# Layers 0 and 1 of an adjacency network: turns written out and reordered, one power operation, aggregation with the resident transposed adjacency

## The edit

In both layers the hardware loop is replaced by turns written out (`unrolled`), and order and lags of the parts are new. In layer 0 the second inverse deviation comes from algebra: the variance of a normalised row is v / (v + eps), so both factors come from one power operation on eight columns; the residual with the normalised row is one operation with two per-row factors instead of four and an addition. The normalisation of the finished rows moves from VectorE to ScalarE. The weights are loaded from ScalarE's queue. In the recurrence, the first 64 steps each put one product of AT with a column of ones in place of one warming product, which gives the row sums. In layer 1 the loads, row sums, scaling and transposes of the adjacency are gone; AT is used as the stationary operand, the product comes out with rows on partitions, 1/rowsum is applied on VectorE after it, the root term and the bias are added on VectorE, the ReLU is folded into the residual addition, both normalisations go to ScalarE, and the hidden states are transposed straight from their strided place without GpSimd's copy.

```diff
--- before.py
+++ after.py
@@ -209,25 +209,17 @@
                 pool.wait_ge(s.zero, 1)
                 pool.affine_select(out=ident[:], in_=ident[:], compare_op=ALU.not_equal, fill=1.0, base=0,
                                    pattern=[[-1, P]], channel_multiplier=1).then_inc(s.const, 1)
-
-            @block.sync
-            def _(sp):
-                weight("rel", [H, H], a["L0_gnn_W_rel"], sp, load0)
-                weight("root", [H, H], a["L0_gnn_W_root"], sp, load0)
-                weight("g0", [H, 1], column(a["L0_gnn_ln_gamma"]), sp, load0)
-                weight("be0", [H, 1], column(a["L0_gnn_ln_beta"]), sp, load0)
-                weight("b0", [H, 1], column(a["L0_gnn_b_rel"]), sp, load0)
         N0 = 5 * 16
         W = weights
 
 
-        s = sems("l0", "in0 in1 adjT_ps adjT raw mv var rstd t1 t2 t3 t3b t4 r2 xn x1 h_ps hT hw_ps hw conv relu back x2 "
-                       "raw2 mv2 var2 rstd2 xn2 x_ps xT")
+        s = sems("l0", "in0 in1 adjT_ps adjT raw mv var pw rstd r2 xn x1 h_ps hT hw_ps hw conv relu back x2 "
+                       "raw2 mv2 var2 rstd2 n2 m2 xn2 x_ps xT")
         adj_v = a["adj"].rearrange("(g b) i j -> g i b j", b=G)
         x_v = a["x"].rearrange("(g b) t h -> g t b h", b=G)
-
-        def dgroup(v, i):
-            return v[i] if isinstance(i, int) else v[bass.ds(i, 1)].rearrange("a p b c -> (a p) b c")
+        PWB = sb("PWB", [P, 2, 2, 2, G])
+        NMR = sb("NMR", [P, 2, G])
+        NEG = sb("NEG", [P, 2, G])
 
         with nc.Block() as block:
...
             @block.sync
@@ -235,9 +227,9 @@
                 def load(i, par, half):
                     reused(sp, s.adjT_ps, i, 2)
                     sin = (s.in0, s.in1)[par]
-                    sp.dma_start(STAGE[:, par].rearrange("p (b j) -> p b j", b=G), dgroup(adj_v, i)).then_inc(sin, 16)
-                    sp.dma_start(cols(X, i).rearrange("p (b j) -> p b j", b=G), dgroup(x_v, i)).then_inc(sin, 16)
-                pipelined(sp, NG, [(0, load)])
+                    sp.dma_start(cols(X, i).rearrange("p (b j) -> p b j", b=G), x_v[i]).then_inc(sin, 16)
+                    sp.dma_start(STAGE[:, par].rearrange("p (b j) -> p b j", b=G), adj_v[i]).then_inc(sin, 16)
+                unrolled(NG, [(0, load)])
 
             @block.vector
             def _(v):
@@ -248,44 +240,91 @@
                 def norm(i, par, half):
                     v.wait_ge(s.r2, i + 1)
                     reused(v, s.h_ps, i, 2)
-                    normalise(v, i, par, WA, MV, RS, 4, s.xn)
-
-                    normalise(v, i, par, WC, MV, RS, 1, s.t4)
-                    v.wait_ge(s.t4, i + 1)
-                    v.tensor_tensor(cols(X, i), cols(X, i), WC[:, par], ALU.add).then_inc(s.x1, 1)
+                    for k in range(G):
+                        last = v.tensor_scalar(tile(WA[:, par], k), cols(X, i, GW, k * H, H), MV[:, par, k, 0:1],
+                                               PWB[:, par, 1, 1, k:k + 1], ALU.subtract, ALU.mult)
+                    last.then_inc(s.xn, 1)
+
+                def plain(i, par, half):
+                    for k in range(G):
+                        x = cols(X, i, GW, k * H, H)
+                        last = v.tensor_scalar(x, x, RS[:, par, 0, k:k + 1], RS[:, par, 1, k:k + 1], ALU.mult, ALU.subtract)
+                    last.then_inc(s.x1, 1)
 
                 def add(i, par, half):
                     v.wait_ge(s.back, i + 1)
                     v.wait_ge(s.x1, i + 1)
+                    reused(v, s.m2, i, 2)
                     v.tensor_tensor(cols(X, i), cols(X, i), PS[4], ALU.add).then_inc(s.x2, 1)
                     wait_apart(v, s.x2, i + 1)
                     statistics(v, i, par, STATSB, MVB, s.raw2, s.mv2)
-
-                def norm2(i, par, half):
-                    v.wait_ge(s.rstd2, i + 1)
-                    reused(v, s.x_ps, i, 2)
-                    normalise(v, i, par, WE, MVB, RSB, 1, s.xn2)
-                pipelined(v, NG, [(3, norm2), (1, norm), (0, stats), (2, add)])
+                unrolled(NG, [(0, stats), (1, norm), (3, add), (1, plain)])
 
             @block.gpsimd
             def _(pool):
                 def dev(i, par, half):
-                    inverse_deviation(pool, i, par, MV, RS, s.mv, s.var, s.rstd)
-
-                    pool.wait_ge(s.rstd, i + 1)
-                    pool.tensor_tensor(RS[:, par, 2, :], MV[:, par, :, 1], RS[:, par, 1, :], ALU.mult).then_inc(s.t1, 1)
-                    pool.wait_ge(s.t1, i + 1)
-                    pool.tensor_tensor(RS[:, par, 3, :], RS[:, par, 2, :], RS[:, par, 1, :], ALU.mult).then_inc(s.t2, 1)
-                    pool.wait_ge(s.t2, i + 1)
-                    pool.tensor_tensor(RS[:, par, 2, :], RS[:, par, 3, :], epsilon[:], ALU.add).then_inc(s.t3, 1)
-                    pool.wait_ge(s.t3, i + 1)
-                    pool.tensor_tensor(RS[:, par, 3, :], RS[:, par, 2, :], mhalf[:], ALU.pow).then_inc(s.t3b, 1)
-                    pool.wait_ge(s.t3b, i + 1)
-                    pool.tensor_tensor(RS[:, par, 4, :], RS[:, par, 3, :], RS[:, par, 1, :], ALU.mult).then_inc(s.r2, 1)
+
+                    pool.wait_ge(s.mv, i + 1)
+                    pool.tensor_scalar(PWB[:, par, 0, 0, :], MV[:, par, :, 1], EPS, None, ALU.add).then_inc(s.var, 1)
+                    pool.tensor_scalar(PWB[:, par, 0, 1, :], MV[:, par, :, 1], 1.0 + EPS, EPS * EPS, ALU.mult, ALU.add).then_inc(s.var, 1)
+                    pool.wait_ge(s.var, 2 * i + 2)
+                    pool.tensor_tensor(PWB[:, par, 1], PWB[:, par, 0], mhalf[:].unsqueeze(1).to_broadcast([P, 2, G]), ALU.pow
+                                       ).then_inc(s.pw, 1)
+                    pool.wait_ge(s.pw, i + 1)
+                    pool.tensor_tensor(RS[:, par, 1, :], MV[:, par, :, 0], PWB[:, par, 1, 0, :], ALU.mult)
+                    pool.tensor_scalar(RS[:, par, 0, :], PWB[:, par, 1, 0, :], 1.0, None, ALU.add).then_inc(s.r2, 1)
 
                 def dev2(i, par, half):
+                    reused(pool, s.xn2, i, 2)
+                    pool.wait_ge(s.mv2, i + 1)
+                    pool.tensor_scalar(NEG[:, par], MVB[:, par, :, 0], -1.0, None, ALU.mult).then_inc(s.n2, 1)
                     inverse_deviation(pool, i, par, MVB, RSB, s.mv2, s.var2, s.rstd2)
-                pipelined(pool, NG, [(0, dev), (2, dev2)])
+                    pool.wait_ge(s.rstd2, i + 1)
+                    pool.wait_ge(s.n2, i + 1)
+                    pool.tensor_tensor(NMR[:, par], NEG[:, par], RSB[:, par, 1, :], ALU.mult).then_inc(s.m2, 1)
+                unrolled(NG, [(0, dev), (3, dev2)])
+
+            FEAT_v = FEAT[:].rearrange("p (t b) -> p b t", b=B)
+
+            @block.scalar
+            def _(act):
+                def relu(i, par, half):
+                    act.wait_ge(s.conv, i + 1)
+                    reused(act, s.back, i, 2)
+                    act.activation(WD[:, par], PS[3], ACT.Relu, bias=W["b0"][:]).then_inc(s.relu, 1)
+
+                def hT(i, par, half):
+                    act.wait_ge(s.h_ps, i + 1)
+                    reused(act, s.conv, i, 2)
+                    act.activation(WB[:, par], PS[1], ACT.Identity, scale=W["g0"][:], bias=W["be0"][:]).then_inc(s.hT, 1)
+
+                def norm2(i, par, half):
+                    act.wait_ge(s.m2, i + 1)
+                    reused(act, s.x_ps, i, 2)
+                    for k in range(G):
+                        last = act.activation(tile(WE[:, par], k), cols(X, i, GW, k * H, H), ACT.Identity,
+                                              scale=RSB[:, par, 1, k:k + 1], bias=NMR[:, par, k:k + 1])
+                    last.then_inc(s.xn2, 1)
+
+                def hw(i, par, half):
+                    act.wait_ge(s.hw_ps, i + 1)
+                    reused(act, s.conv, i, 2)
+                    act.copy(WC2[:, par], PS[2]).then_inc(s.hw, 1)
+
+                def adjT(i, par, half):
+                    act.wait_ge(s.adjT_ps, i + 1)
+                    act.copy(cols(AT, i), PS[0]).then_inc(s.adjT, 1)
+
+                def xT(i, par, half):
+                    act.wait_ge(s.x_ps, i + 1)
+                    act.copy(FEAT_v[:, G * i:G * i + G, :], PS[5].rearrange("p (b t) -> p b t", b=G)).then_inc(s.xT, 1)
+                weight("rel", [H, H], a["L0_gnn_W_rel"], act, load0)
+                weight("root", [H, H], a["L0_gnn_W_root"], act, load0)
+                weight("g0", [H, 1], column(a["L0_gnn_ln_gamma"]), act, load0)
+                weight("be0", [H, 1], column(a["L0_gnn_ln_beta"]), act, load0)
+                weight("b0", [H, 1], column(a["L0_gnn_b_rel"]), act, load0)
+                act.wait_ge(load0, N0)
+                unrolled(NG, [(3, relu), (2, hT), (4, norm2), (2, hw), (0, adjT), (4, xT)])
 
             @block.tensor
             def _(pe):
@@ -326,41 +365,10 @@
                     reused(pe, s.xT, i, 1)
                     transpose4(pe, PS[5], WE[:, par], s.x_ps)
                 pe.wait_ge(load0, N0)
```

(186 more changed lines are left out.)

53 lines of the change are left out of this document (4 added, 49 removed).

## What the kernel has to compute

```python
def _layernorm(x, axis=-1, eps=1e-05):
    m = jnp.mean(x, axis=axis, keepdims=True)
    v = jnp.var(x, axis=axis, keepdims=True)
    return (x - m) / jnp.sqrt(v + eps)
...
def _L0_gnn_ref(x, adj, W_rel, b_rel, W_root, ln_gamma, ln_beta):
    h = layer_norm(x, ln_gamma, ln_beta)
    agg = jnp.einsum('bij,bjh->bih', adj, h)
    conv = jnp.einsum('bkh,ho->bko', agg, W_rel) + b_rel + jnp.einsum('bkh,ho->bko', h, W_root)
    return x + jax.nn.relu(conv)
...
def _L1_gnn_ref(x, adj, weight, bias):
    adj_norm = adj / (jnp.sum(adj, axis=-1, keepdims=True) + EPS)
    h_neigh = jnp.einsum('bnm,bmf->bnf', adj_norm, x)
    h_concat = jnp.concatenate([x, h_neigh], axis=-1)
    h = jnp.einsum('bnk,ko->bno', h_concat, weight) + bias
    return jax.nn.relu(h)
...
x = x + _L0_gnn_ref(_layernorm(x, axis=-1), adj, ...)
x = x + _L0_ffn_ref(_layernorm(x, axis=-1), ...)      # a recurrence of 128 steps
x = x + _L1_gnn_ref(_layernorm(x, axis=-1), adj, ...)
```

## Baseline

| | before |
|---|---|
| median of 3 runs | 2054.09 us (2053.57 to 2059.69) |
| the profiled execution's own time | 2054.29 us |
| span of the profile | 2052.6 us |
| TensorE busy | 1712.4 us (83%) |
| VectorE busy | 1180.6 us (58%) |
| ScalarE busy | 878.1 us (43%) |
| GpSimd busy | 810.5 us (39%) |
| mean granted TensorE clock | 0.889 of full |

### One profiled run, no edit

The page is one execution under the profiler, slowest core; times in us unless marked ns, Lnnn a source line. Parts: engine busy times, 40 slices in busy tenths (PEclk is TensorE's granted clock), DMA queues, the critical chain, the costliest instruction groups (busy, mean ns, idle before and its releaser), DMA issues. The chain is left out here.

```text
span 2052.6 us, 43609 instructions
## 1 busy us (share of the span) xinstructions
PE 1712.4 (83%) x13074; PEld 1406.3 (69%) x13074; DVE 1180.6 (58%) x4462; ACT 878.1 (43%) x2731; POOL 810.5 (39%) x1312
## 2 busy tenths in 40 slices
PE   4666999997674996679999779989999978884995
PEld 3555777776564996568888656769999945553663
DVE  5663333336884675659999864423333357763542
ACT  2333444443333664246666423326666635440000
POOL 3441000002331664531111167755656534553665
PEclk9888999998887998569999859999999989995886
DMA  2110000001001442000000131112222252105331
GB/s 75 52 41 8 1 1 1 1 1 29 26 29 52 127 123 63 0 1 3 3 2 3 58 88 46 51 52 67 72 72 72 70 127 79 57 27 93 97 81 37
DMA packets 138132, 96.85 MB, mean 47 GB/s; under 512 B 25551, under 2 KB 128754, under 8 KB 137925
## 3 DMA queue, kind: packets, MB, share of 16 engines
q1 hardware_dynamic: 117444, 65.72, 12.0%
q0 software_dynamic: 13568, 25.90, 3.9%
q10 hardware_dynamic: 6912, 2.65, 0.7%
HBM read 62.94 MB, written 33.35 MB: 47 GB/s over the span
## 5 line engine op out<-in xcount | busy, mean ns | idle before, releaser
L1198 POOL DMA_INDIRECT scratch_made<-FEAT x136 | 153.3, 1127 | 123.1 <-DVE FEAT L1487 120.0
L1356 ACT ACTIVATE FEAT<-BANKS,EXP 128x128 f32<-128x128 f32 x544 | 155.0, 368 | 82.7 <-PE BANKS L1309 82.7
L195 PE MATMUL BANKS<-ident,WA 128*128 128x128 f32 x256 | 55.6, 356 | 142.7 <-DVE WA L189 142.1
L1051 ACT ACTIVATE EXP<-BANKS,NEGMAX 128x128 f32<-128x128 f32 x512 | 139.0, 382 | 59.6 <-DVE NEGMAX L1063 59.6
L412 PE MATMUL BANKS<-FEAT,ident 128*128 128x256 f32 x588 | 150.0, 383 | 0.0
L1309 PE MATMUL BANKS<-FEAT 128*128 128x128 f32 x1088 | 145.5, 277 | 0.0
L1318 PE MATMUL BANKS<-AUX,FEAT 128*128 x1088 | 144.4, 276 | 0.4 <-ACT FEAT L1356 0.4
L195 PEld LDWEIGHTS BANKS<-ident,WA 128*128 128x128 f32 x256 | 36.8, 180 | 155.4 <-DVE WA L189 136.3
L1190 POOL DMA_INDIRECT scratch_sent<-FEAT,POS x128 | 123.6, 966 | 38.9 <-issue 37.5
L488 POOL COPY WF<-AUX 128x512 f32 (+1 forms) x16 | 17.5, 1099 | 303.1 <-POOLq L101 303.1
L1309 PEld LDWEIGHTS BANKS<-FEAT 128*128 128x128 f32 x1088 | 133.9, 194 | 0.0
(11 more groups left out here) (380 smaller groups left out, 4623.0 us busy)
## 6 DMA issues: line engine op xcount, KB each, us to landing
EXP<-in_L_ffn_W SPq DMA_DIRECT2D x128, 128.0 KB, 2.1
FEAT<-scratch_sent SPq DMA_DIRECT2D x136, 64.5 KB
STAGE<-in_adj SPq DMA_DIRECT2D x32, 256.0 KB, 3.0
EXP<-scratch_made SPq DMA_DIRECT2D x32, 256.0 KB, 3.4
FEAT<-scratch_sent SPq DMA_DIRECT2D x96, 65.5 KB, 1.9
X<-in_x SPq DMA_DIRECT2D x16, 256.0 KB, 3.2
scratch_sent<-NONE SPq DMA_DIRECT2D x48, 65.5 KB, 3.4
scratch_sent<-FEAT,POS POOLq DMA_INDIRECT x192, 2.3
```

The source lines that it names most:

```text
L195: last = pe.transpose(tile(ps, k), tile(src, k), ident[:])
L1051: last = act.activation(tile(EXS[:, par], 4 * k + n), tile(PS[j], c), ACT.Exp, bias=NEGMAX[:, par, 4 * k + n:4 * k + n + 1])
L1198: pool.indirect_dma_start(out=made2, out_offset=bass.IndirectOffsetOnAxis(ap=XI_I[:, t % R_IN, H:ROW2], axis=0), in_=YO[:, t % R_OUT, :], ...
L1356: last = act.activation(tile(HR[:, t % R_H], c), tile(PS[2 + t % 2], c), ACT.Gelu, bias=BT[:, c, t:t + 1])
```

## Measured

Faster: a run takes 3.8% less time than it did.

| | before | after |
|---|---|---|
| the profiled execution's own time | 2054.29 us | 1975.07 us |
| span of the profile | 2052.6 us | 1973.3 us |
| ratio after / before | | 0.9624, 95% interval 0.9591 to 0.9656 |
| TensorE / VectorE / ScalarE / GpSimd busy | 1712 / 1181 / 878 / 811 us | 1669 / 1110 / 928 / 802 us |

The median of all 12 executions of the kernel after is 2050.61 us and not near 1975 us, since 9 of them took 2048 to 2060 us at a mean granted TensorE clock of 0.841 to 0.849 and 3 took 1974 to 1985 us at 0.890 to 0.897, of which alone the ratio is made. All 12 of the kernel before took 2050 to 2064 us. So most executions of the kernel after took as long as those of the kernel before; where the 75 us went is the subject of the last experiment.

A forecast was written before the change was run, and what follows sets the result against it. TensorE was to bound layer 0 and a loop through ScalarE's queue layer 1; gains of 45 and 40 us, the recurrence unchanged, made 85 us, rounded down to 80, so 1974 us, range 1955 to 2003 us.

The forecast's parts named there:

- the 5 us that had been taken off for new waits: Whole kernel: the summed gain of 85 us was rounded down to 80 us for waits the new order makes.
- The wait of VectorE for GpSimd's powers goes: Layer 0: VectorE's wait of 3.02 us a turn for GpSimd's power operations was to go.
- A turn of 7.0 us in layer 0, a gain of 45 us: Layer 0: turn from 9.99 to 7.0 us, 48 us over 16 turns; lag gives back about 6, earlier load gains 3.
- TensorE's 6.1 us of work per turn: Layer 0: TensorE's work per turn, from 30.6 us busy in 50 us, was to become the bound.
- 0.9 us for handovers: Layer 0: allowance on top of TensorE's 6.1 us of work, giving the estimated turn of 7.0 us.
- A turn of 7.3 us in layer 1, a gain of 40 us: Layer 1: 2.5 us a turn saved, 40 us over 16; 5 us gained at the start against 5 for deeper lag.
- ScalarE's queue as the loop that holds the turn: Layer 1: ScalarE's queue, with the transposes and product between its parts, makes a loop of about 7.3 us.
- The recurrence keeps its time: Recurrence: its time was to stay the same, with no gain or loss counted.
- a product only replaces another one: Recurrence: the reason given for no change in its time, the row-sum product standing in for a warming product.
- the danger: Recurrence loses its clock for 64 steps, ScalarE holds both layers to 10 us a turn: about 2065 us; slower had chance 0.03.

The follow-up runs named there:

- the last experiment: Kernel after with the row sums of the recurrence's first 64 steps beside the third warming product, not in its place; ratio 0.9621 to the kernel before.

## Afterwards

### Why the prediction was right in its sum and wrong in both of its parts

The forecast was 1974 us in a range of 1955 to 2003 us, with 0.95 for faster. The profiled execution took 1975.07 us, and the ratio of 0.9624 (0.9591 to 0.9656) says 1977 us. That holds for the executions in which the recurrence kept its clock, 3 of 12; the other 9 took 2048 to 2060 us, as long as the kernel before. The main cause of the gain is layer 0, whose graph part takes 68.3 us less (177.82 to 109.56 us), above all because the new order of its parts frees VectorE of a wait of 3.0 us in each turn (a turn is one pass of the software pipeline over a group, 16 in each graph part); with that order alone and the old arithmetic it took 38.0 us less.

That the sum came out is luck. Layer 0 gave 23 us more than its 45 us and layer 1 27 us less than its 40 us; the 4 us that this leaves, and 1.8 us lost in the recurrence and behind layer 1, are about the 5 us that had been taken off for new waits.

**The wait of VectorE for GpSimd's powers goes: right.** Before, VectorE normalised a group in the turn in which its statistics had just been handed to GpSimd. With the order alone the turn fell from 9.99 to 7.10 us with no wait left. Turns written out in the old order left it at 9.98 us and the kernel at 1.0019 (0.9996 to 1.0042) of its time, so the end of the hardware loop did nothing. With both powers put back in the new order layer 0 lost only some 8 us.

**A turn of 7.0 us in layer 0, a gain of 45 us: the term that was too small.** The turn is 5.39 us and the gain 68.3 us. The step that failed took TensorE's 6.1 us of work per turn as fixed and added 0.9 us for handovers. The 6.1 us were read at a granted clock of 0.83; at 1.00, which the denser turns had, the same instructions take 4.9 us (45.3 us in 50 us with 5.39 us a turn). The Trainium skill, page "TensorE: Matmul & The Clock Gate", section "HAM oscillation — how this bites in real kernels", tells of a kernel in which waits for transfers between bursts of products put the array back to its lower clock again and again. The trace agrees, here with waits for VectorE: with TensorE waiting 3.8 to 3.9 us for a normalisation in each turn the clock was 0.83, and 1.00 where that wait had gone, or with the order alone had fallen to 1.65 us.

That TensorE with its handovers would be the bound was nearly right. ScalarE and TensorE wait only for each other, in a loop of 5.39 us; VectorE's parts follow each other without a gap through 5.36 us, so the two limits lie 0.03 us apart. Where one normalisation of 1.03 us was moved back from ScalarE to VectorE, VectorE did set the turn: 6.42 us in the mean, and a layer 0 that ended 13.1 us later. So the 68.3 us are 38.0 us of the order, 17.2 us of what else changed with that normalisation still on VectorE (the one power, the addition less, the loads at the start), and 13.1 us of its move to ScalarE; each figure is from one profile, and the end of layer 0 varied by 1.4 us over five profiles with the same layer 0.

**A turn of 7.3 us in layer 1, a gain of 40 us: the step that failed.** The turns are 9.12 us in the mean and layer 1 gained 12.9 us. The prediction counted ScalarE's queue as the loop that holds the turn. It overlooked a loop through one PSUM bank: the transposes of the hidden states wait for VectorE's addition of the group before, that addition stands in VectorE's queue behind the scaling and the statistics of an older group, these wait for TensorE's product, and that product stands in TensorE's queue behind the transposes. TensorE's products stood 3.6 us a turn for it, and in 120 us of that stage its granted clock was 0.86. The loop took 8.02 us in turns with a clock of 1.00 and 9.18 to 10.31 us in the others. The new order made it, as the two kernels' queues tell: the kernel before had the same one bank, but there the addition stood ahead of the statistics of the older group, and TensorE had no such wait between 490 and 630 us.

With the transposes going to two banks in turn, the turn was 6.18 us in the mean, the clock 1.00 from 445 to 520 us, and the stage took 114.4 us in place of 149.5 us, so that ScalarE's queue was no limit at 7.3 us either. The Trainium skill, page "PSUM — Partial Sum Buffer", section "Summary: rules for kernel authors", says to aim products at a different bank where one is being read. The gain of 35 us agrees with it; here the price of the one bank was a wait on a semaphore. The turn read for the kernel before, 9.86 us, was a long one; twelve of them took 9.46 us in the mean. So of the 12.9 us the twelve middle turns gave only 4.1 us, and 8.8 us came before them, at the start of the stage, where the wait for weights and GpSimd's copy is gone.

**The recurrence keeps its time: right only where the clock holds.** In the profile it took 302.5 us before and 302.9 us after. The step "a product only replaces another one" failed in 9 of 12 executions. The prediction had named the danger, that the thinner warming products (products into a bank that nobody reads) cost the recurrence its clock for 64 steps, with 2065 us in all, but only together with a ScalarE that holds both layers to 10 us a turn. The clock alone was enough: in a profile of such an execution it stood at 0.50 up to the end of those 64 steps, with steps of 3.41 us in place of 2.27 us and 74 us more in the recurrence, while layer 0 kept its gain. With the third warming product kept beside the row sum, none of 15 executions had any of it, and the kernel took 0.9626 (0.9598 to 0.9654) of the time before. The chances of 0.02 for the same time and 0.03 for slower were too small for a path whose start could be seen in the diff.

**Not shown.** What made the clock stay low in one execution and not in the next was not found. The new arithmetic of layer 0 was not run by itself. For the finished row VectorE now has four operations in place of four and an addition, and 0.7 us a turn is what is left for that addition, between 7.10 us with the order alone and 6.38 us in most turns with the normalisation moved back. Whether layer 1's addition, put ahead in VectorE's queue, would do what the second bank does was not tried, nor the second bank and the kept warming product together. Why the stage behind layer 1 is 1.5 us longer was not looked into.

### What to carry to other kernels

When engines run a software pipeline with fixed queues, look first at which part stands ahead of which, and follow each buffer with one copy back through the queues: a loop that runs through two engines makes a turn as long as the sum of both, while all engines look half idle, and an order (layer 0) or a second bank (layer 1) cures it without any work saved. Take a turn as the mean of many and not from one. And before you call one engine the limit, compare its turn with that of the loops beside it: in layer 0 two limits lay 0.03 us apart. TensorE's busy time from a stretch with a low granted clock isn't its work at the new pace. A kernel with thin products in the place of warming products has to be executed many times before its time is believed: here they took back 74 us in 13 of 20 executions of the kernel after, and nothing in the others.

### What the chip showed that was not expected

The same kernel on the same inputs had the recurrence at either of the two levels from one execution to the next. With TensorE busy for 85.00 of 85 us by the records the granted clock stayed at 0.50, 1.2 GHz, over more than 200 us, in a stage that began with TensorE idle for 7.8 us for its weights and that had a mean clock of 0.68 in its first 15 us also where it rose to 1.00 afterwards; it rose between 330 and 350 us, where the steps have all their warming products again. GpSimd's power takes 1.01 us for four columns and 1.73 us for eight, where an addition of four columns takes 0.20 us.
